# Plain weight transfers with one-hot ordering, normalisation first, and 64-row halves for the scores, in one four-stage kernel

## What was changed

- The 24 indirect transfers go. The three weights of the last feed-forward come by plain transfers in their own order, on the queue of SyncE behind the weights of the second attention. GpSimd makes one-hot rows from the list (six of 128 x 768), TensorE counts with them which rows are used and how often, and sums the rounded down weights with them into their places (36 products); gate and up stay in their own order.
- The diagonal matrices by which scales were spread over the partitions are replaced by a broadcast of the scale's column as the stationary operand and the identity as the moving one.
- GpSimd no longer adds and subtracts in the float8 rounding of the weights; VectorE does it, between the maxima of the second attention. The column maximum of the down weights is taken earlier, in the first feed-forward.
- The zero-padded queries become products over 64 rows each, on either half of the array, and the selector matrix is a broadcast column of the identity.
- The first normalisation comes before the rotary arguments. Fills are made as float32.

```diff
-        pickb = sb("pickb", [P, PICKS, S0, P], BF16)
...
-        with nc.sbuf_tensor("QT", [P, TILES, NG0, S0, P], BF16) as QT:
+        with nc.sbuf_tensor("QT", [P, TILES, NG0, P], BF16) as QT:
...
-        qtT = sb("qtT", [P, TILES, R1, P], BF16)
+        qtT = sb("qtT", [P, TILES, R1, P], F32R)
...
+        def rows_of(strip):
+            return slice(STRIP0 * strip, STRIP0 * (strip + 1))
+
+        def pick(i, strip):
+
+            at = STRIP0 * strip + i
+            return identb[:, at:at + 1].to_broadcast([P, P])
...
+                whole = P * (R1 - 1)
+                for n, name in enumerate(("Wg1", "Wu1", "Wd1T")):
+                    sp.dma_start(W8[n][:, 0:R1 - 1, :], ins[name][0:whole, :].rearrange("(r p) n -> p r n", p=P)).then_inc(w8_loaded[n], 16)
+                    sp.dma_start(W8[n][0:ROWS1[-1], R1 - 1, :], ins[name][whole:I1, :]).then_inc(w8_loaded[n], 16)
...
-                p.memset(QT[0:STRIP0, :, :, 1, :].rearrange("p t g n -> p (t g) n"), 0.0).then_inc(padded, 1)
...
-                for r, rows in enumerate(ROWS1):
-                    p.indirect_dma_start(ddidx[0:rows, r:r + 1], None, ins["didx_table"], bass.IndirectOffsetOnAxis(didx[0:rows, r:r + 1], 0)).then_inc(dd_loaded, 16)
-                pool.wait_ge(pool_set, 7)
-                for r, rows in enumerate(ROWS1):
-                    p.indirect_dma_start(W8[2][0:rows, r, :], None, ins["Wd1T"], bass.IndirectOffsetOnAxis(didx[0:rows, r:r + 1], 0)).then_inc(w8_loaded[2], 16)
-                pool.wait_ge(dd_loaded, 16 * R1)
-                for n, name in ((0, "Wg1"), (1, "Wu1")):
-                    for r, rows in enumerate(ROWS1):
-                        p.indirect_dma_start(W8[n][0:rows, r, :], None, ins[name], bass.IndirectOffsetOnAxis(ddidx[0:rows, r:r + 1], 0)).then_inc(w8_loaded[n], 16)
+                pool.wait_ge(ut_ready, DC)
+                pool.wait_ge(packed_ready, 2 * TILES)
+                for r in range(R1):
+                    p.tensor_scalar(OH[:, r, :], iota[:, :], idxf[:, DC + r:DC + r + 1], None, ALU.is_equal).then_inc(oh_ready, 1)
...
                 def scale_down8():
...
-                    link(v.reciprocal(wd8[:, 1, :], wd8[:, 0, :]))
-                    for n in range(2):
-                        for c in range(DC):
-                            last = v.tensor_scalar(diag[:, DC * n + c, :], ident[:, :], wd8[:, n, c:c + 1], None, ALU.mult)
-                    last.then_inc(diag_ready, 1)
+                    v.reciprocal(wd8[:, 1, :], wd8[:, 0, :]).then_inc(wd8_ready, 1)
...
                 for t in tiles:
                     ln_stats(0, t, X)
+                for t in tiles:
+                    ln_norm(0, t, X)
                 rope_arguments()
...
                 ternary(2)
+                down_maxima8()
                 mix_halves0(0)
...
-                for n in range(2):
-                    power_of_two(n)
-                down_maxima8()
-                scale_down8()
+                power_of_two(2)
+                add_power(2)
+                take_power(2)
...
-                s.activation(pickb[:, :, :, :], ident[:, :].rearrange("p (s c) -> p c s", s=S0)[:, 0:PICKS, :].unsqueeze(3).to_broadcast([P, PICKS, S0, P]),
-                             ACT.Copy).then_inc(pick_ready, 1)
...
                     for i in range(UG):
                         for strip in range(S0):
-                            last = mm(bank(strip)[:, P * i:P * (i + 1)], QT[:, t, UG * n + i, strip, :], KT[:, t, UG * n + i, :], start=True, stop=True)
+                            last = mm(bank(strip)[:, P * i:P * (i + 1)], QT[rows_of(strip), t, UG * n + i, :], KT[rows_of(strip), t, UG * n + i, :], start=True, stop=True)
...
+                def count_rows8():
+                    pe.wait_ge(oh_ready, R1)
+                    for c in range(R1):
+                        for r in range(R1):
+                            last = mm(bank(5)[:, c:c + 1], OH[:, r, P * c:P * (c + 1)], onesb[:, 0:1], start=(r == 0), stop=(r == R1 - 1))
+                    last.then_inc(cnt8_made, 1)
+
+                def count_used8():
+                    pe.wait_ge(sel8_ready, 1)
+                    for c in range(R1):
+                        for r in range(R1):
+                            last = mm(bank(5)[:, 8 + c:9 + c], OH[:, r, P * c:P * (c + 1)], sel8b[:, r:r + 1], start=(r == 0), stop=(r == R1 - 1))
+                    last.then_inc(cnt82_made, 1)
+
+                def gather_down8():
+                    pe.wait_ge(q8_ready, 1)
+                    pe.wait_ge(ohc_ready, R1)
+                    for m in range(R1):
+                        for r in range(R1):
+                            last = mm(bank(4 + m // 2)[:, D * (m % 2):D * (m % 2 + 1)], OH[:, r, P * m:P * (m + 1)], q8[2][:, r, :], start=(r == 0), stop=(r == R1 - 1))
+                        if m % 2:
+                            last.then_inc(wdp_made, 1)
...
-                                last = mm(bank(WROW_BANKS[n] + half)[:, lo - HALF1 * half:hi - HALF1 * half], ones[:, :], diagw[:, n, r, lo - P * r:hi - P * r],
+                                last = mm(bank(WROW_BANKS[n] + half)[:, lo - HALF1 * half:hi - HALF1 * half], scale[:, r:r + 1].to_broadcast([P, P]), ident[:, lo - P * r:hi - P * r],
```

More of the change, by code:

```diff
@@ L160, in program @@
         den1, rden1 = sb("den1", [P, PER_BANK]), sb("rden1", [P, PER_BANK])
[L162 to L165, removed]
+        idx, idxf = sb("idx", [P, DC + R1], I32), sb("idxf", [P, DC + R1])
+        cnt8, none8, sel8, sel8b, cnt82 = sb("cnt8", [P, R1]), sb("none8", [P, R1]), sb("sel8", [P, R1]), sb("sel8b", [P, R1], BF16), sb("cnt82", [P, R1])
         sel, cnt = sb("sel", [P, D]), sb("cnt", [P, DC])
-        W8 = [sb(n, [P, R1, D]) for n in ("Wg8", "Wu8", "Wd8")]
+        W8 = [sb(n, [P, R1, D]) for n in ("Wg8", "Wu8")]
         ws8, wi8 = sb("ws8", [P, 2, R1]), sb("wi8", [P, 2, R1])
         wd8 = sb("wd8", [P, 2, DC])
-        diag = sb("diag", [P, 2 * DC, P])
+        ws8u = sb("ws8u", [P, R1])
+        wrow = sb("wrow", [P, 2, I1])
+        colmax = sb("colmax", [P, D])
         xmax, xa, xinv, sx = (sb(n, [P, TILES]) for n in ("xmax", "xa", "xinv", "sx"))
@@ L203, in program @@
         z0 = part(work, 6144, [TILES, BANK])
+        qh = part(work, 7168, [TILES, I0], BF16)
         QT1, QT1b = part(work, 0, [H1, TILES, P]), part(work, 4096, [H1, TILES, P], BF16)
@@ L215, in program @@
         PT1, att1 = (part(ternary_at, 4096 * n, [TILES, H1, P]) for n in range(2))
-        diagw = part(ternary_at, 0, [2, R1, P])
-        e8 = [part(ternary_at, 1536 * (n + 1), [R1, D]) for n in range(2)]
-        q8 = [part(ternary_at, 4608 + 768 * n, [R1, D], BF16) for n in range(2)]
+        e8 = [part(ternary_at, 4096 + 1536 * n, [R1, D]) for n in range(2)]
+        q8 = [part(ternary_at, at, [R1, D], BF16) for at in (8192, 8960, 7168)]
         g1, u1 = (part(ternary_at, I1 * TILES * n, [TILES, I1]) for n in range(2))
@@ L226, in program @@
         yr = part(small, 1536, [TILES, D])
-        wrow = part(small, 0, [2, I1])
+        iota = part(small, 1024, [R1 * P])
+        UT = part(small, 1792, [DC, D], BF16)
+        qhT = part(small, 0, [TILES, IC0, P], BF16)
         wdrow = sb("wdrow", [P, 2, D])
@@ L238, in program @@
         e8.append(part(kv_at, 0, [R1, D]))
-        with nc.sbuf_tensor("QT", [P, TILES, NG0, S0, P], BF16) as QT:
+        with nc.sbuf_tensor("Wd8", [P, R1, D], F32) as Wd8:
+            pass
+        WdP = sb("WdP", [P, R1, D], F32R)
+        W8.append(Wd8)
+        with nc.sbuf_tensor("QT", [P, TILES, NG0, P], BF16) as QT:
             pass
@@ L288, in program @@
         out1_made, x3_ready = sem("out1_made"), sem("x3_ready")
[L290 to L295, removed]
+        ut_ready, cnt_made, sel_ready, w8_sel, wi8_ready, w8_scaled, q8_ready = (
+            sem(n) for n in ("ut_ready", "cnt_made", "sel_ready", "w8_sel", "wi8_ready", "w8_scaled", "q8_ready"))
+        oh_ready, wd_sel, cnt8_made, none_ready, sel8_ready, cnt82_made, cnt82_ready, ohc_ready, wdp_made, wdp_ready = (
+            sem(n) for n in ("oh_ready", "wd_sel", "cnt8_made", "none_ready", "sel8_ready", "cnt82_made", "cnt82_ready", "ohc_ready", "wdp_made", "wdp_ready"))
+        colmax_ready, wdT_made, wd8_ready, wdrow_made, wdrow_ready = (
+            sem(n) for n in ("colmax_ready", "wdT_made", "wd8_ready", "wdrow_made", "wdrow_ready"))
+        wT8_made, wT8_ready, wrow_made, wrow_ready = (
+            sem(n) for n in ("wT8_made", "wT8_ready", "wrow_made", "wrow_ready"))
         q1_ready, q1T_made, q1T_ready, sx_ready, gate1_made, up1_made, g1_ready, silu1_ready, u1_ready, t1_ready = (
@@ L345, in _ @@
                 p.memset(eps[:, :], LN_EPS).then_inc(pool_set, 1)
[L347 to L361, removed]
+                p.memset(zeros_of(V0), 0.0).then_inc(v_padded, 1)
                 pool.wait_ge(v_padded, 1)
                 p.memset(V0[:, :, :, HD0:HD0 + 1], 1.0).then_inc(v_padded, 1)
-                pool.wait_ge(padded, 4)
```

(121 more changed lines are left out.)

110 lines of the change are left out of this document (58 added, 52 removed).

## The program it belongs to

```python
def _reorder_quantize_x(x, idx):
    scale = jnp.max(jnp.abs(x)) / GLOBAL_DIV
    xr = (x / scale)[:, idx]
    scale_x = jnp.max(jnp.abs(xr), axis=1, keepdims=True) / FP8_MAX
    qx = _fp8(xr / scale_x)
    return (qx, scale_x, scale)

def _qlinear(qx, scale_x, scale, W, idx, out_idx=None):
    Wr = W[:, idx]
    w_scale = jnp.max(jnp.abs(Wr), axis=1, keepdims=True) / FP8_MAX
    qw = _fp8(Wr / w_scale)
    y = qx * scale_x @ (qw * w_scale).T * scale
    if out_idx is not None:
        y = y[:, out_idx]
    return y
```

## The kernel as it stood

| what | value |
|---|---|
| time, median of 3 runs (lowest to highest) | 218.39 us (209.26 to 222.46) |
| span of the profiled execution, slowest core | 208.2 us |
| spans of all cores in it | 191.9 to 208.2 us |
| die 0 (cores 0 to 3), median span, granted TensorE clock | 192.8 us, 0.829 |
| die 1 (cores 4 to 7), median span, granted TensorE clock | 206.2 us, 0.901 |
| busy on the slowest core: PE, DVE, ACT, POOL | 75%, 65%, 48%, 42% |
| moved by the DMA queues: hardware, software | 9.90 MB, 2.30 MB |

### Its profile

The page is one execution under the profiler, slowest core; times in us unless marked ns, Lnnn a source line. Parts: engine busy times, 40 slices in busy tenths (PEclk is TensorE's granted clock), DMA queues, the critical chain, the costliest instruction groups (busy, mean ns, idle before and its releaser), DMA issues.

```text
span 208.2 us, 2892 instructions; the slowest of 8 cores (191.9 to 208.2 us)
## 1 busy us (share of the span) xinstructions
PE 155.3 (75%) x1105; PEld 114.4 (55%) x1105; DVE 134.6 (65%) x275; ACT 99.3 (48%) x169; POOL 88.4 (42%) x80
## 2 busy tenths in 40 slices
PE   6609911100987997978899985879999999998773
PEld 2206600000675875854786563658788988883331
DVE  4796800002698897689999699892260980849991
ACT  2318600002667667479987674043766233282311
POOL 8997777730092000001990029965039000020660
PEclk9999965555589998799999999589999999999999
DMA  5999524320000005992000000000000000000001
GB/s 119 274 348 311 147 89 115 99 63 0 3 0 3 0 5 176 248 319 68 0 0 3 0 2 0 0 0 3 0 3 0 0 3 0 0 0 2 0 3 50
DMA packets 8016, 12.78 MB, mean 61 GB/s; under 512 B 1426, under 2 KB 6290, under 8 KB 7746
## 3 DMA queue, kind: packets, MB, share of 16 engines
q1 hardware_dynamic: 6434, 9.90, 15.4%
q0 software_dynamic: 1152, 2.30, 4.4%
q10 hardware_dynamic: 416, 0.39, 0.7%
HBM read 12.33 MB, written 0.26 MB: 60 GB/s over the span
## 4 chain that ended last, share of the span: by engine, by line
PE 44%; DVE 25%; another core or an unknown queue 13%; ACT 9%; DMA 3%; issue 2%; POOL 2%; SPq 0%; ACTq 0%
PE psum L1352 5%; PE psum L1260 4%; PE psum L1337 4%; PE psum L1322 4%; PE psum L1299 3%; DMA freq<-in_freq 3%; DVE ternary L659 2%; PE psum L1359 2%; DVE diag L672 2%; DVE turns L455 2%; PE psum L1173 2%; PE psum L1286 2%; PE psum L1226 2%; ACT QT L900 1%
## 5 line engine op out<-in xcount | busy, mean ns | idle before, releaser
L395 POOL TENSOR_SCALAR ternary<-ident,ws 128x128 f32<-128x128 f32 x12 | 8.9, 756 | 34.5 <-DVE wi L650 34.5
L1359 PE MATMUL psum<-warm,onesb 128*128 128x512 bf16 x75 | 21.6, 430 | 1.6 <-POOL eps L345 1.6
L503 DVE COPY work<-psum 128x1024 bf16<-128x1024 bf16 x2 | 1.4, 686 | 24.7 <-remote 24.7
L1299 PE MATMUL psum<-xnT,Wq 128*128 128x256 f32 x64 | 16.5, 415 | 0.5 <-ACT xnT L875 0.5
L871 ACT ACT_TABLE_LOAD x11 | 14.1, 1283 | 2.0 <-issue 1.8
L1352 PE MATMUL psum<-heads,work 128*128 128x256 f32 x64 | 15.0, 380 | 0.0
L1299 PEld LDWEIGHTS psum<-xnT,Wq 128*128 128x128 f32 x64 | 13.1, 211 | 2.7 <-issue 0.7
L902 ACT ACTIVATE work<-psum 128x1024 bf16<-128x1024 bf16 x2 | 2.0, 1022 | 26.4 <-remote 26.4
L1359 PEld LDWEIGHTS psum<-warm,onesb 128*128 128x128 bf16 x75 | 7.5, 108 | 10.0 <-issue 2.8
L1352 PEld LDWEIGHTS psum<-heads,work 128*128 128x128 f32 x64 | 11.7, 190 | 1.3
L414 POOL TENSOR_TENSOR ternary<-ternary 128x704 f32<-128x704 f32 x1 | 1.7, 1671 | 24.7 <-DVE ternary L705 24.7
(11 more groups left out here) (245 smaller groups left out, 450.6 us busy)
## 6 DMA issues: line engine op xcount, KB each, us to landing
Wq<-in_Wq SPq DMA_DIRECT2D x1, 2048.0 KB, 11.9
heads<-in_Wo SPq DMA_DIRECT2D x1, 2048.0 KB, 17.8
ternary<-in_Wg0T SPq DMA_DIRECT2D x1, 1024.0 KB, 9.3
ternary<-in_Wu0T SPq DMA_DIRECT2D x1, 1024.0 KB, 11.3
ternary<-in_Wd0T SPq DMA_DIRECT2D x1, 1024.0 KB
kv<-in_Wk SPq DMA_DIRECT2D x1, 512.0 KB
kv<-in_Wv SPq DMA_DIRECT2D x1, 512.0 KB
X<-in_x SPq DMA_DIRECT2D x1, 256.0 KB, 4.1
```

Of the source, the lines that this page charges most:

```text
L395: last = p.tensor_scalar(diagw[:, n, r, :], ident[:, :], ws8[:, n, r:r + 1], None, ALU.mult)
L1299: last = mm(bank(n % 2)[:, D * i:D * (i + 1)], Wq1[:, c, HD1 * h:HD1 * (h + 1)], xnT[:, c, :, :].rearrange("p t n -> p (t n)"), start=(c = ...
L1359: mm(bank(b), onesb[:, :], warm[:, :], start=True, stop=True)
```

## Measured

Run time went down by 12.4%.

The kernel after takes 183.8 us (median of 4 runs, 183.17 to 195.14), the kernel before 214.3 us (median of 4, 209.26 to 222.46). The ratio is 0.876, 95% interval 0.872 to 0.880: about 26 us of 210 are gone. It is taken from the executions that were not lengthened by a lower granted clock; in the others, of either kernel, two to four cores ran at one and ended 10 to 14 us later.

A forecast was written before the change was run, and what follows sets the result against it. The prediction took the slowest core's chain of waits, with a 26.37 us standstill, as the bound. Its sum was 191.9 - 5.4 - 2 + 2.7 - 6.6 + 5 + 2 = 187.6 us; it forecast 188 us, range 178 to 204.

The forecast's parts named there:

- The main cause: Slowest core, from 24.13 us: a 26.37 us standstill while GpSimd issues indirect transfers; without them, none on any core.
- One reading of the prediction: In the 26.37 us from 24.13 us on, ScalarE and VectorE wait for the first packed transposes.
- The base, 191.9 us: Whole kernel: core 0's span, without the standstill, instead of the slowest core's 208.2 us, as the start of the sum.
- Start, 5.4 us less: At the start, the 3.59 us argument step and 1.80 us of selector building leave the chain: minus 5.4 us.
- Two score products side by side, 2 us less: Halved row groups let two score products run together; eight units of 0.55 us, twice each: perhaps minus 2 us.
- counts, 2 us more: 72 one-column count products, half hidden behind the last exponentials: plus 2 us.
- Column maximum, 2.7 us more in the first feed-forward: The 2.72 us maximum moves to the end of the first feed-forward, where VectorE sets the pace: plus 2.7 us.
- Diagonals and maximum gone, 6.6 us less: Second attention loses the column maximum, and the four diagonals of 3.92 us go too: minus 6.6 us.
- one-hot product, 5 us more: 36 new products of the one-hot rows with 256 columns: estimated plus 5 us.
- The strongest way to no gain: Standstill stays, its 26.37 us lengthened by 2 MB of early-queued plain weights; counts and product fully exposed: about 211 us.

## Afterwards

### Why the prediction was right

Predicted were 188 us and a clear gain; measured are 183.8 us. The main cause is the one that was forecast: the 24 indirect transfers that GpSimd issued from 14.7 to 44 us held TensorE, VectorE and ScalarE of die 1 still for up to 26 us. With plain transfers in their place in the kernel before, and only the ordering of the rows left out, the time fell from 209 to 185.5 us in the execution without a low clock, where the whole change gives 26 us; with 18 of them put into the kernel after it rose from 184 to 201 us; with half of them the standstill was 8 us; issued later, the standstill came later. A second gain was not forecast. The kernel with only the indirect transfers gone took 197.5 us in 8 of 9 executions, because cores ran at a clock of 0.83 to 0.90, and the kernel after met that clock in 1 of 8. Why is not known. One reading of the prediction was wrong, though no term hung on it: ScalarE and VectorE were said to wait for the first packed transposes, but on one core of die 1 all of these had run by 25.5 us, and ScalarE took them at 36.6 and 50.3 us.

The mechanism was right. That the sum came within 4 us of the time is in part luck, as its sizes were off in both directions. The medians, in us from one landmark to the next, over cores that the low clock spared (for the kernel before the four cores of die 1, for the two others all eight; the medians of the stretches do not add up exactly to that of the span):

| stretch | before | only the indirect transfers gone | after |
|---|---|---|---|
| start to the first maxima | 52.7 | 28.6 | 21.4 |
| first attention, to the first rotation | 34.4 | 35.3 | 35.2 |
| first feed-forward, to the queries | 32.5 | 32.5 | 40.0 |
| second attention, to the transposed scores | 28.8 | 28.8 | 22.6 |
| to its residual addition | 26.5 | 26.5 | 28.8 |
| second feed-forward, to the end | 30.9 | 30.9 | 32.5 |
| span of the median core | 206.2 | 183.3 | 179.4 |

**The base, 191.9 us, was mis-sized.** It was the span of core 0, which issued the same transfers and did not stand still. But core 0 ran at a clock of 0.829, and in other executions of the kernel before the cores of die 0 with a clock of 0.94 or more ended at 178 to 183 us. So the prediction gave the standstill 16 us where it was worth 23 (206.2 against 183.3). The clock stood in the row used. Part of this error was hidden by another: the sum counts a core's span as if it were the time, and the time lies about 2 us above the span of the slowest core (184.2 against 181.9 us in the profiled execution of the kernel after), which in turn ends 2.5 us after the median core.

**Start, 5.4 us less: right.** 28.6 became 21.4, 7.2 us less. The normalised rows no longer wait behind the rotary arguments and the selectors, and VectorE's rotary steps, one of which took 3.59 us beside GpSimd's fills, take 0.17 us each.

**Two score products side by side, 2 us less, and counts, 2 us more: right as a sum.** Eight products take 0.33 us instead of 0.55, but the 72 one-column products stand in the chain with 1.00 and 1.05 us and the step between them, from 46.6 to 49.4 us. The first attention stays at 35 us.

**Column maximum, 2.7 us more in the first feed-forward: far too small.** The maximum took 2.84 us, but the stretch grew by 7.5 us. What the prediction left out is what GpSimd does meanwhile: it now scales the six one-hot blocks for 15.1 us. VectorE and GpSimd in the timeline of core 2 after:

```profile
69.92 15.13 POOL L418 TENSOR_SCALAR turned<-turned,cnt 128x768 bf16<-128x768 bf16 x6
70.00 0.84 DVE L656 SCALAR_TENSOR_TENSOR ws8u<-cnt,ws 128x6 f32<-128x6 f32 x1
...
72.14 1.93 DVE L550 TENSOR_SCALAR ternary<-ternary 128x2048 bf16<-128x2048 f32 x1
...
74.11 1.19 DVE L552 TENSOR_SCALAR ternary<-ternary 128x2048 bf16<-128x2048 bf16 x1
75.22 2.84 DVE L679 TENSOR_REDUCE colmax<-Wd 128x256 f32<-128x1536 f32 x1
```

The same two steps in the kernel with only the indirect transfers gone, core 2, where GpSimd is busy too, but with 12 scalings of 128 x 128:

```profile
70.87 8.92 POOL L391 TENSOR_SCALAR ternary<-ident,ws 128x128 f32<-128x128 f32 x12 [30.88 <-DVE wi L646]
...
75.34 1.28 DVE L542 TENSOR_SCALAR ternary<-ternary 128x2048 bf16<-128x2048 f32 x1
76.66 0.73 DVE L544 TENSOR_SCALAR ternary<-ternary 128x2048 bf16<-128x2048 bf16 x1
```

Together they take 3.12 instead of 2.01 us (1.91 us earlier in that trace, where GpSimd is idle), and a step on six elements a row takes 0.84 us. With the maximum's 2.84 us that is 4.8 of the 5.4 us by which VectorE's mixing of the halves comes later, 20.6 us after the first rotation instead of 15.2. TensorE idles meanwhile and runs at half clock afterwards, where its spread products come (window, length, busy us and instructions of PE, PEld, DVE, ACT, POOL, then granted clock, DMA share, GB/s):

```profile
83.60:90.40 6.80, 5.87 (x33) 5.47 (x34) 5.73 (x13) 3.55 (x6) 1.46 (x1) 0.50 0.00 0
```

0.50 is the 1.2 GHz level; the 14 spread products take 2.88 us in the chain at it, against 1.56 us in the kernel with only the indirect transfers gone. That the scalings slow VectorE and that the clock sets the rest of the 7.5 us is read from the traces, not tried by a run.

**Diagonals and maximum gone, 6.6 us less, one-hot product, 5 us more: the second attention gained 6.2 us, not 1.6.** The product was about right, 3.93 us. The stretch also changed hands, which the prediction did not say: the chain of waits of the kernel before runs through VectorE from 121.4 to 139.1 us, and in the kernel after it stays on TensorE from 97.9 us to the transposed scores at 120.7. What was left out is that the old rounding shared its work between GpSimd and VectorE, and that VectorE lost by it. The kernel before, core 7:

```profile
123.37 4.08 POOL L408 TENSOR_TENSOR Wg<-Wg,ternary 128x1536 f32<-128x1536 f32 x1 [13.64 <-DVE ternary L659]
...
124.18 4.08 DVE L659 TENSOR_SCALAR ternary<-ternary 128x1536 f32<-128x1536 f32 x1
```

VectorE's step of 4.08 us ends 0.8 us after GpSimd's. The same step on the gate weights, just before it, took 0.96 us (at 122.32 us), and so it does in the kernel after:

```profile
101.10 0.96 DVE L667 TENSOR_SCALAR kv<-kv 128x1536 f32<-128x1536 f32 x1
102.09 1.76 DVE L671 TENSOR_TENSOR Wd<-Wd,kv 128x1536 f32<-128x1536 f32 x1
```

The Trainium skill, "SBUF — State Buffer", section "Who interferes with whom", says that VectorE and GpSimd share one pair of ports, and that for the instructions that use it the first to issue holds it for the whole instruction while the other waits. The trace agrees: 4.08 us beside GpSimd, 0.96 us alone.

**The last stretches, not in the sum: 3.9 us more.** The transposes of the up weights moved between the shifted scores (2.3 us), and the last product reads its weights as four-byte numbers: on core 2 it takes 1.78 us for the first tile, in a stretch at half clock, and 1.18 us for the second, where both took 0.93 to 0.95. These two causes are read from the traces, not tried. The window of the first of the two, columns as above:

```profile
172.40:175.80 3.40, 3.40 (x11) 1.74 (x11) 2.22 (x4) 0.00 (x0) 1.99 (x2) 0.50 0.00 2
```

Apart from the base, the terms came to 4.3 us less; measured are 2 us in the time and 3.9 us in the span of the median core, so this part of the sum came out by errors that cancel: 7.5 us where 2.7 were forecast, against 6.2 where 1.6 were, and 3.9 us that were not in it. The strongest way to no gain that was named, a standstill that is not made by the indirect transfers, is ruled out by the kernel without them.

### What to carry to other kernels

Where a chain of waits holds a long piece that no engine, transfer or semaphore explains, compare the same window on a core of the other die, and look at what GpSimd issues in it: here 24 of the 26 us lay there. Before a core is taken as the base of a sum, look at its granted clock: 0.829 instead of 0.95 was worth 12 us. When work is moved between VectorE and GpSimd, price each step with what the other engine does at the same moment; the stretch with six small scalings on GpSimd and one moved maximum grew by 7.5 us, where the maximum alone takes 2.8.

### What was not expected of the hardware

- Indirect transfers issued by GpSimd brought the other three engines of a core almost to rest: on all four cores of die 1 and on none of die 0, in each of the four traces of kernels that issue them, although both dies issued one every 1.2 us and moved 91 to 100 GB/s. It lasted 8 us with 12 transfers, 16 to 21 us with 18 and 24 to 26 us with 24 (20 to 22 us where the 24 were issued later). It began 6 to 10 us after the first was issued and ended 1 to 8 us after the last. What in the chip does it, and why one die alone, stays open. No run tells whether it takes indirect transfers or any steady issuing by GpSimd, nor whether the recording of the trace takes part. The Trainium skill, "SBUF — State Buffer", section "SBUF: two separate sides", describes the reverse case: a VectorE instruction keeps GpSimd from writing descriptors, and the transfer waits. The trace does not agree with that as the cause here: on core 7 VectorE ran nothing from 30 to 42 us, and GpSimd went on issuing.
- A lower granted clock came over pairs of neighbouring cores, often while the other pair of the same die was spared, from 55 to 65 us on, and moved their end from about 181 us to between 190 and 196 us without a standstill, and from about 206 us to 218 or 219 us with one.
